# Query tiles filled from SBUF without a scratch tensor in DRAM, and four identity products at the start of each attention unit

### Which function is being tuned?

```python
x = x + tanh(g_xattn[0]) * attention(layernorm(x), ctx, ctx)   # softmax(q k^T / 4) v, keys = values = ctx
h = layernorm(x)
x = x + tanh(g_ffn[0]) * ((silu(h @ gate_w.T * gate_s) * (h @ up_w.T * up_s)) @ down_w.T * down_s)
```

### What does the change do?

Queries go straight from `qt_parts` in SBUF into the query tile, in four transfers a unit (two parts, each twice), each of 128 rows of 1 KB into 16 partitions. `q_parts` and its semaphores are gone. So that the rows of a head group lie in the right order, the layer norm writes its columns as (unit, depth, head). `qt_parts` is free once its transfers have landed. Before the first T product of every unit but the first, four 128x128 identity products are put into the same PSUM tile, after the same wait. The load of the first feed-forward chunk and its norm are placed one step later.

```diff
-    q_parts = nc.dram_tensor("q_parts", [B, UNITS, D, 2, UH, S], F32).ap()
...
-            def store_q(b, c):
-
+            def pass_q(u):
+
+                b, k = divmod(u, UNITS)
+                c, j = divmod(k, 2)
                 sp.wait_ge(qt_lo_done, 2 * b + c + 1)
-                for j in range(2):
-                    for part in range(2):
-                        sp.dma_start(q_parts[b, 2 * c + j, :, part, :, :].rearrange("d h s -> h d s"),
-                                     qt_parts[c][:, part, j, :].bitcast(F32)).then_inc(qt_stored[2 * c + j], 16)
-
-            def load_q(u):
-
-                b, k = divmod(u, UNITS)
-                sp.wait_ge(qt_stored[k], 32 * (b + 1))
                 if u >= QSLOTS:
                     waited(sp, sp_passed)
                     sp.wait_ge(t_done, 2 * PAIRS * (u - QSLOTS + 1))
                 waited(sp, sp_passed)
-                src = q_parts[b, k].rearrange("d part h s -> (d part) h s")
-                for r in range(2):
-                    sp.dma_start(q_st[u % QSLOTS][r * 2 * D:(r + 1) * 2 * D, :, :].bitcast(F32), src).then_inc(q_in[u % QSLOTS], 16)
+                for part in range(2):
+                    rows = qt_parts[c][:, part, j, :].bitcast(F32)
+                    for r in range(2):
+                        at = r * 2 * D + part
+                        sp.dma_start(q_st[u % QSLOTS][at:at + 2 * D - 1:2, :, :].bitcast(F32),
+                                     rows).then_inc(q_in[u % QSLOTS], 16)
...
                 if u + 4 < ALL:
-                    load_q(u + 4)
+                    pass_q(u + 4)
                 if u + 2 < ALL:
                     place_maxima(u + 2)
-                if k == 0 and not first and not last:
-                    store_q(b + 1, 1)
...
-                if b is NORMS and k == 1:
+                if b is NORMS and k == 2:
...
-                if k == 3 and norming:
-                    store_q(b + 2, 0)
...
+            def by_depth(row):
+                return row.rearrange("p (k d h) -> p k h d", k=UNITS, d=D)
+
+            def by_head(row):
+                return row.rearrange("p (k h d) -> p k h d", k=UNITS, d=D)
...
-                norm_tiles(b, ST, x_ring[b % XSLOTS], x_norm, ST * (b + 1), x_normed)
+                norm_tiles(b, ST, x_ring[b % XSLOTS], x_norm, ST * (b + 1), x_normed, by_depth, by_head)
...
                 if reused:
-                    pool.wait_ge(qt_stored[2 * c], 32 * b)
-                    pool.wait_ge(qt_stored[2 * c + 1], 32 * b)
+                    for v in range(UNITS * (b - 1) + 2 * c, UNITS * (b - 1) + 2 * c + 2):
+                        pool.wait_ge(q_in[v % QSLOTS], 64 * (v // QSLOTS + 1))
...
+                if started:
+
+                    pe.wait_ge(exp_done, 2 * PAIRS * u - 1)
+                    keep_busy(BRIDGE)
                 shifted(b, k, 0, started)
                 shifted(b, k, 1, started)
```

More of the change, by code:

```diff
@@ L63 @@
 WARMUP, BUSY = 24, 4
+BRIDGE = 4
 RSCALE = 1.0 / float(D) ** 0.5
@@ L194, in build @@
         qt_lo_done = sem("qt_lo_done")
-        qt_stored = [sem(f"qt_stored{k}") for k in range(UNITS)]
         q_in = [sem(f"q_in{k}") for k in range(QSLOTS)]
@@ L328, in _ @@
             load_x(1)
-            store_q(0, 0)
             for k in range(2):
-                load_q(k)
-            store_q(0, 1)
-            load_q(2)
+                pass_q(k)
+            pass_q(2)
             load_v(0)
-            load_q(3)
+            pass_q(3)
             sp.wait_ge(x_normed, 2 * ST)
             load_x(2)
-            store_q(1, 0)
             place_maxima(0)
@@ L350, in step @@
                     place_maxima(1)
-                    store_q(1, 1)
                 if u + 4 < ALL:
-                    load_q(u + 4)
+                    pass_q(u + 4)
                 if u + 2 < ALL:
                     place_maxima(u + 2)
-                if k == 0 and not first and not last:
-                    store_q(b + 1, 1)
                 if k == 0 and b >= 2:
@@ L367, in step @@
                     load_k(b + 2)
-                if b is NORMS and k == 1:
-                    for q in range(UNITS):
-                        sp.wait_ge(qt_stored[q], 32 * B)
+                if b is NORMS and k == 2:
+                    for v in (ALL - 4, ALL - 3):
+                        sp.wait_ge(q_in[v % QSLOTS], 64 * (v // QSLOTS + 1))
                         waited(sp, sp_passed)
@@ L443, in _, with norm_tiles @@
                 pool.memset(tile[ZROW:DROWS, :, :].bitcast(F32), 1.0).then_inc(filled, 1)
-            def norm_tiles(rows, n, src, dst, tiles, done):
+            def by_depth(row):
+                return row.rearrange("p (k d h) -> p k h d", k=UNITS, d=D)
+            def by_head(row):
+                return row.rearrange("p (k h d) -> p k h d", k=UNITS, d=D)
+            def norm_tiles(rows, n, src, dst, tiles, done, to=lambda row: row, of=lambda row: row):
                 pool.wait_ge(moments_done, tiles)
@@ L459, in norm_tiles @@
                 for t in range(n):
-                    pool.tensor_scalar(dst[:, t, :], src[:, t, :], rstd[:, t:t + 1], shift[:, t:t + 1],
+                    pool.tensor_scalar(to(dst[:, t, :]), of(src[:, t, :]), rstd[:, t:t + 1], shift[:, t:t + 1],
                                        ALU.mult, ALU.add).then_inc(done, 1)
@@ L587, in norm_chunk @@
                     pool.wait_ge(qt_turned, 2 * B)
+                    for v in (ALL - 2, ALL - 1):
+                        pool.wait_ge(q_in[v % QSLOTS], 64 * (v // QSLOTS + 1))
                 norm_tiles(B + c, CT, c_ln, c_norm, ST * B + CT * (c + 1), c_normed)
@@ L619, in _ @@
                     step(b, k, False, b == LAST)
-                    if b == LAST and k == 0:
+                    if b == LAST and k == 1:
                         norm_chunk(0, False)
@@ L796, in _ @@
                     step(b, k, False, b == LAST)
-                    if b is NORMS and k >= 2:
-                        for t in range(2 * k - 4, 2 * k - 2):
+                    if (b, k) in ((NORMS, 3), (LAST, 0)):
+                        for t in range(2 * (b - NORMS), 2 * (b - NORMS) + 2):
                             chunk_moments(0, t)
@@ L874, in step @@
                 if last and k == 2:
-                    for q in range(UNITS):
-                        act.wait_ge(qt_stored[q], 32 * B)
+                    for v in range(ALL - UNITS, ALL):
+                        act.wait_ge(q_in[v % QSLOTS], 64 * (v // QSLOTS + 1))
                     rows_high(0, 0, 1)
@@ L940, in scores @@
                 if t == 0:
-                    pe.wait_ge(q_in[u % QSLOTS], 32 * (u // QSLOTS + 1))
+                    pe.wait_ge(q_in[u % QSLOTS], 64 * (u // QSLOTS + 1))
                     pe.wait_ge(keys_done, 2 * b + h + 1)
```

### What does the profiler show before the change?

One profiled execution on the slowest core, in us unless ns is written; L12 is line 12 of the kernel. 1 busy time (PEld: TensorE's weight loads), 2 busy tenths in 40 slices (PEclk: granted clock), 3 DMA queues, 4 the chain that ended last, 5 costly groups with the idle time before them and its releaser, 6 DMA issues.

```text
span 598.8 us, 8013 instructions
## 1 busy us (share of the span) xinstructions
PE 551.3 (92%) x2769; PEld 388.7 (65%) x2769; DVE 318.4 (53%) x434; ACT 242.7 (41%) x434; POOL 258.7 (43%) x317
## 2 busy tenths in 40 slices
PE   3799998999979898896988999999999999999995
PEld 2785655655546454553644578888888888888883
DVE  5577876558848778385784243343423433252223
ACT  1007774447737567373464522222223222222220
POOL 7544465435736657364243042525134422543222
PEclk9799996559979889598595999999999999999998
DMA  3767777566695967659510050001400140002001
GB/s 105 182 167 220 203 209 209 144 197 172 196 261 164 260 181 211 152 145 252 122 67 36 2 176 1 0 2 70 140 0 0 53 158 0 0 35 106 0 1 72
DMA packets 32307, 69.94 MB, mean 117 GB/s; under 512 B 3985, under 2 KB 15249, under 8 KB 29713
## 3 DMA queue, kind: packets, MB, share of 16 engines
q1 hardware_dynamic: 32272, 69.49, 41.0%
HBM read 52.18 MB, written 25.43 MB: 130 GB/s over the span
## 4 chain that ended last, share of the span: by engine, by line
PE 72%; DMA 11%; POOL 4%; DVE 4%; SPq 4%; issue 2%; ACT 2%; DVEq 0%; POOLq 0%
PE gu_ps L1134 27%; PE acc_ps L1145 14%; PE t_ps L965 9%; DMA q_st<-q_parts 8%; PE s_ps L947 8%; PE o_ps L979 8%; PE tr_ps L986 2%; DMA q_parts<-qt_parts 2%; DVE negmax L652 2%; PE t_ps L1009 1%; PE tr_ps L933 1%; POOL keys L500 1%; PE gu_ps L995 1%; SPq L289 1%; ACT probs L840 1%
## 5 line engine op out<-in xcount | busy, mean ns | idle before, releaser
L652 DVE TENSOR_REDUCE negmax<-s_ps 128x4 f32<-128x1024 f32 x128 | 152.6, 1221 | 84.9 <-PE s_ps L947 83.6
L840 ACT ACTIVATE probs<-t_ps 128x512 f32<-128x512 f32 x256 | 149.0, 595 | 76.1 <-PE t_ps L965 69.6
L1134 PE MATMUL gu_ps<-xt_hi,w_sb 128*128 128x512 f32 x352 | 139.7, 397 | 0.4 <-DVE hid L768 0.4
L1134 PE MATMUL gu_ps<-xt_lo,w_sb 128*128 128x512 f32 x352 | 138.8, 394 | 0.0
L965 PE MATMUL t_ps<-q_st,keys 67*128 67x512 f32 x256 | 125.8, 508 | 1.2 <-ACT probs L840 0.9
L947 PE MATMUL s_ps<-keys,q_st 65*128 65x256 f32 x512 | 98.2, 320 | 23.6 <-DMA q_st<-q_parts 22.6
L593 POOL TENSOR_TENSOR hid_lo<-hid,hid_hi 128x512 fp32r<-128x512 f32 x44 | 56.8, 1291 | 144.7 <-ACT hid_hi L901 144.7
L947 PEld LDWEIGHTS s_ps<-keys,q_st 65*128 65x128 f32 x512 | 87.4, 220 | 35.8 <-DMA q_st<-q_parts 22.5
L763 DVE SCALAR_TENSOR_TENSOR silu<-th,gu_ps 128x512 f32<-128x512 f32 x44 | 30.3, 688 | 136.9 <-ACT th L893 136.9
L965 PEld LDWEIGHTS t_ps<-q_st,keys 67*128 67x128 f32 x256 | 54.4, 219 | 73.7 <-ACT probs L840 49.2
L979 PE MATMUL o_ps<-probs,v_aug 128*32 128x512 f32 x512 | 82.7, 724 | 0.0
(11 more groups left out here) (59 smaller groups left out, 451.7 us busy)
## 6 DMA issues: line engine op xcount, KB each, us to landing
q_st<-q_parts SPq DMA_DIRECT2D x64, 256.0 KB, 5.0
w_scratch<-weights SPq DMA_DIRECT2D x16, 528.0 KB, 5.7
w_sb<-w_scratch SPq DMA_DIRECT2D x16, 528.0 KB, 6.6
q_parts<-qt_parts SPq DMA_DIRECT2D x64, 128.0 KB
x_ring<-x SPq DMA_DIRECT2D x8, 512.0 KB, 6.1
k_raw<-ctx_t SPq DMA_DIRECT2D x32, 128.0 KB, 3.1
x_scratch<-x_ring SPq DMA_DIRECT2D x8, 512.0 KB, 4.5
c_ln<-x_scratch SPq DMA_DIRECT2D x4, 1024.0 KB, 7.1
```

What stands on the lines that cost most here:

```text
L652: dve.tensor_reduce(negmax[u % 2][:, 4 * t:4 * t + 4], s_ps[t % 2][:, :, :], AX.X, ALU.max, negate=True).then_inc(max_done, 1)
L840: act.activation(probs[:, tt, i, :], t_ps[j % 2][:, :], ACT.Exp, scale=RSCALE).then_inc(exp_done, 1)
L1134: mm = pe.matmul(gu_ps[slot][:, half, :], as_kind(w[:, k, i * P:(i + 1) * P]), as_kind(part[:, k, :]), start=(k == 0 and part is xt_hi), s ...
```

### How long did it take before?

| what | value |
|---|---|
| time, median of 3 | 608.82 us (592.86 to 609.21) |
| profiled execution | 600.63 us, span 598.8 us |
| TensorE (PE) busy | 551.3 us (92%) |
| VectorE, ScalarE, GpSimd busy | 318.4, 242.7, 258.7 us |
| mean granted clock | 0.906 |
| DMA traffic | 69.94 MB in 32307 packets |
| first and last T product start | 44.4 and 339.0 us |
| issue of one store of `qt_parts` on SyncE, median | 571 ns |

### Faster or slower?

Faster: a run takes 5.8% less time than it did.

The changed kernel took 560.27 us (median of 4, 558.15 to 560.98); the kernel before took 602.51 us over the four runs now at hand (592.86 to 609.21). The ratio is 0.942, 95% interval 0.935 to 0.948: faster by about 6%. It counts only the fast runs of the kernel before (592.86 and 596.2 us, the other two being slow ones), so the fall is 34 us by them and 42 us by the medians. The profiled execution has a span of 558.1 us, 40.7 us less than before. The first T product starts at 42.4 us (44.4 before), the last at 298.2 us (339.0 before), so 38.8 of the 40.7 us were gained between them (294.6 less 255.8).

What follows compares the result with a forecast made beforehand. Up to the attention's end, TensorE was taken as the bound, losing time to query-tile waits and low clock. 608.8 us less 42 regained, less 2 at the start, plus 4 for identity products gave 569 us, range 546 to 600.

Steps and rivals of the forecast that it cites:

- regained loss: Between the first T product and the end of the attention: two thirds of TensorE's loss regained, about 42 us.
- waits and low clock: TensorE's two losses up to the attention's end: 22.6 us of query-tile waits, some 40 us from low clock; 60 to 65 us together.
- 2 us at the start: At the kernel's start, a store and a load lie in the chain; 2 us counted as regained.
- the reason for taking only two thirds: Query-tile transfers, 5.4 us against roughly 7 us a unit, fit with little room beside the weight traffic.
- 0.4 a microsecond: Between 90 and 330 us, each microsecond at the lower clock loses about 0.4, some 40 us over about 100 us.
- The step from query waits to the low clock: In the attention, low-clock stretches begin after query waits in the chain; about 100 us at 1.2 instead of 2.4 GHz.
- the store that a load had to wait for: Before each query tile's load: a store, 4.2 us behind its issue, which the new route removes.
- strongest way to the other side: Query-tile transfers: 16,384 1 KB packets land late, TensorE waits in most units, about 625 us; slower by over 2% 0.07.
- about 0.4 us of slack a unit: TensorE's slack in each unit, against 0.45 us a unit of identity products, 14 us for 31 units if unhidden; 4 us counted.
- The sum of 569 us: Whole kernel: the predicted time, 608.8 - 42 - 2 + 4 = 569 us, range 546 to 600.

### Why was the prediction right, and where it was not?

**The main cause.** The gain comes from the new route of the queries alone: with it and without the identity products the kernel took 553.5 us, where the kernel before took 596.7 us on the same chip. The identity products alone did not change the time (596.3 us). TensorE had waited 22.6 us for query tiles, and no such wait is left; the clock, at 1.2 GHz for about 100 us of the attention before, is there for some 10 us now, and for some 20 us with the route alone.

**The size of the regained loss came out right, in part by luck.** The prediction priced waits and low clock at 60 to 65 us, 22.6 of waits and about 40 of low clock, and took two thirds, 42 us, as regained, and 2 us at the start. The route alone gained 43.3 us (596.72 less 553.46). But the reason for taking only two thirds, that some tiles would still be late, was wrong: none was. What is missing from the full sum lies elsewhere. In the trace of the route alone TensorE waited longer for the split row maxima, 9.5 us in 14 waits where the kernel before had 4.3 us, it had a new wait of 4.8 us for VectorE, and some 20 us of the attention were still at the low clock, worth about 8 us at the prediction's own 0.4 a microsecond: together an estimated 18 us. The 2 us at the start are not shown to come from the route. The first T product starts at 44.4 and 44.7 us in the two profiled kernels with the old route and at 44.1 us with the new route alone; the 42.4 us of the changed kernel goes with a start without a low stretch.

**A wait takes the clock down, whatever it is for: shown.** The step from query waits to the low clock rested on their order in the trace. When VectorE was held up once in the kernel with the new route alone, with 0.4 us of waiting for query tiles in the whole run, TensorE waited 4.5 us, and the granted clock went from 1.00 to 0.50 for about 14 us. At the same time of the kernel without the delay the clock is at 1.00. The changed kernel still has one such place of its own, a wait of 4.7 us for VectorE, which is busy with the test of the weight bits; the busy time around it, in 4 us stretches:

```profile
270.00:274.00 4.00, 3.65 (x19) 1.45 (x18) 3.69 (x5) 3.09 (x7) 3.83 (x6) 1.00 0.01 4
274.00:278.00 4.00, 0.00 (x0) 0.00 (x0) 3.83 (x5) 0.81 (x2) 3.42 (x5) 0.90 0.35 131
278.00:282.00 4.00, 3.34 (x15) 2.41 (x19) 2.37 (x7) 0.80 (x2) 2.87 (x4) 0.50 0.01 4
```

TensorE has no matmul from 274 to 278 us, and at 278 the clock (third figure from the end) is at 0.50, half of 2.4 GHz. The Trainium skill, "TensorE: Matmul & The Clock Gate", Part 1, says that the throttled state is the default, that activity releases it, and that there are only the two rates; by that rule, the trace agrees on the two rates, with the stretches here at 1.00 and 0.50 and values between only where a change falls inside one. How soon activity releases it differs widely here: in the kernel before the clock once stayed at 0.50 for 41 us with TensorE busy throughout.

**Why the tiles had been late: the step that was incomplete.** The prediction blamed the store that a load had to wait for, 4.2 us from issue to landing. That wait is not needed for the loss: with the old stores put back beside the new route, and no transfer waiting for them, the kernel took 597.1 us, as slow as before. The larger part is SyncE's time. Ahead of a tile's transfers SyncE waited for GpSimd's low parts of other units and then spent 2.5 us on four stores. With that time spent on transfers of single rows, almost without bytes and with no transfer into a tile waiting for them, the kernel took 582.4 us; with half of that time, after the same waits for GpSimd, 556.9 us. So of the 43 us some 25 to 29 belong to SyncE's time in that place: 29 if the times are taken as they stand (582.4 less 553.5), 25 if each is counted from the kernel before on its own chip. The other 15 us need something that the single rows lack. With the full stores and no wait for them it was 597.1 us, with stores of 16 bytes a row whose landing the tiles waited for 597.7 us; but both of these also move some 9,200 packets more than the route alone, where the single rows add 258, so bytes, landing wait and number of packets are not told apart, and how they share the loss in the kernel before is open. With all stores in full but issued behind the tile's transfers it took 576.0 us. There TensorE hardly waited for query tiles (1.9 us); 6 us were lost ahead of the first T product, and GpSimd's split of the row maxima was late in its place (16.7 us of waits).

The Trainium skill, "DMA: Bandwidth & Descriptors", Rules for kernel authors, says that spreading transfers over several issuing engines brings no bandwidth and "only saves sequencer issue time". That issue time is the larger part of what counted here, by the 582.4 us above; the first half of the rule no run here shows, as all transfers went through SyncE.

**DMA packets were no obstacle.** The prediction's strongest way to the other side, 625 us, was that 16,384 packets of 1 KB would land too late. They landed 3.4 us after issue (median), near the 3.1 us of the key loads from which it was judged, although the DMA engines were as busy as before (share 0.69 from 60 to 270 us, 0.70 before).

**The identity products: their work was read at half its size, and their effect on the clock was missed.** They were read as 0.45 us a unit; they are 0.89, since a product shows as two instructions. The prediction then let about 0.4 us of slack a unit hide most of it, and counted 4 us. The slack is there: four units at full clock took 29.6 us without the products (6.8, 7.6, 8.0 and 7.2) and 31.4 us with them (7.6, 7.6, 8.1 and 8.1), so 0.45 us a unit stay visible, an estimated 14 us for 31 units. Some 6 us of these came back: in the kernel without the products two units in a low stretch from 114 to 127 us took 10.5 and 11.4 us in place of 7.6 and 8.0, and with the products there is no such stretch. What is left, about 8 us, fits the 6.8 us between 560.3 and 553.5 us. The two times come from different chips, but each lies within 3 us over four runs. So the products do raise the mean clock, from about 0.974 to 0.987 beside the new route and from 0.908 to 0.942 beside the old one. That they do it by taking up the time in which TensorE waited fits the waits for the split row maxima, 9.5 us without them and 1.6 us with them, but no run shows it by itself. They do not shorten a low stretch that has begun: with them the clock was at 0.50 for about 17 us after a wait of 3.6 us. In time they cost about as much as they give beside the old route, and 7 us more beside the new one.

The sum of 569 us is 9 us above 560.3. It was counted down from 608.8 us, which lies high in the scatter of the kernel before (592.9 to 609.2 us). Its net fall of 40 us stands beside a measured one of 34 us if only the two faster runs of the kernel before are counted, and 42 us by the medians.

### What carries over to other kernels?

Price a transfer by what it costs the engine that issues all of them, at the place where it stands in the order, and not only by its bytes and its latency: a store that nobody waits for can still make the next tile late. A wait of a few microseconds on TensorE, and now and then one of about 1 us, was followed here by a low stretch of 3 to 41 us, so look first for the few late tiles; here their removal was worth about twice the waits themselves (43 us for 22.6 us). Once they are gone, another chain sets the pace; filler work that cost nothing beside the old waits is then paid for.

### What did the runs show of the hardware?

- SyncE's time for a transfer goes with its shape, not with its bytes: four of 128 rows mostly took 2.5 us, with 1 KB or with 16 bytes a row; eight of one row took 2.2 to 2.5 us, four of them 1.1 to 1.3 us. A transfer of row maxima into a query tile, 16 KB, took 0.67 us (median) where a load of `x` rows, 512 KB, took 0.48 us.
- The clock stayed low for very different times after a wait: 41 us after one of 2.0 us in the kernel before (from about 94 to 134 us, with TensorE busy throughout), 14 and 17 us after the waits placed by hand (4.5 and 3.6 us), 41 us after one of 0.9 us in the slowest run with four one-row stores. What sets the length was not found.
- In the kernel without identity products it also fell after a single wait of 1.5 us, while the waits of about 0.5 us left it up.
